# A fused attention and feed-forward layer on eight cores: attention steps spaced over more slots, weight sums staged from slot 55, first loads of X issued one by one

## The diff under test

The second tile's logits, exponential, move and PV of every group come 2 to 7 slots later, the first tile's PV 4 slots later, and the values' product 8 slots after queries and keys instead of 1. The blocks of product 3 go by the staging buffers as well, so 64 blocks are staged and 16 are built in place, where it was 48 and 32. Staging begins at slot 55 (was 69), at 0.6 slots a block (0.58), and so ends at slot 92 (was 96); its last 16 blocks use six buffers of the eight. ReLU is on ScalarE from unit 56 (was 64). The eight loads of the first super group's quarters of X, and the additions of b2 to them, are issued one every two slots instead of all at one slot. The planner takes attention's own items ("o") as ready 5 or 8 slots later.

```diff
@@ -43,7 +43,7 @@
 NW = S0 + NSUP * NCF
 SEND = S0 + 2 * NCF * NSUP
 NRING = 5
-STAGED_AT = 69
+STAGED_AT = 55
 KEPT_AT = 104
 NPIECE = len(PIECES)
 FIRST = [sum(PIECES[:p]) for p in range(NPIECE)]
@@ -71,7 +71,7 @@
 
 QK_AT = {20: 0, 28: 1, 37: 2}
 QK_AT.update({32 * (g - 1) + 3: g for g in range(XBAR - 1, NG)})
-VV_AT = {slot + 1: g for slot, g in QK_AT.items()}
+VV_AT = {slot + (1 if g < XBAR else 8): g for slot, g in QK_AT.items()}
 LOGITS_AT, PROBS_T_AT, MOVE_AT, EXP_AT, PV_AT = {}, {}, {}, {}, {}
 LOAD_AT, STATS_AT, NORM_AT, TRANS_AT, RES_LOAD_AT, B2_AT, WO_AT = {}, {}, {}, {}, {}, {}, {}
 LAGS = {}
@@ -123,13 +123,13 @@
     _base, _a = 32 * (_g - 1), 2 * _g
     for _s in range(n_seg(_a)):
         LOGITS_AT[_base + 5 + _s] = (_a, _s)
-        LOGITS_AT[_base + (16, 18, 20, 21)[_s]] = (_a + 1, _s)
-    EXP_AT[_base + 10], EXP_AT[_base + 22] = _a, _a + 1
-    MOVE_AT[_base + 13], MOVE_AT[_base + 25] = _a, _a + 1
-    PV_AT[_base + 23], PV_AT[_base + 34] = _a, _a + 1
+        LOGITS_AT[_base + (18, 20, 22, 24)[_s]] = (_a + 1, _s)
+    EXP_AT[_base + 10], EXP_AT[_base + 26] = _a, _a + 1
+    MOVE_AT[_base + 13], MOVE_AT[_base + 29] = _a, _a + 1
+    PV_AT[_base + 27], PV_AT[_base + 41] = _a, _a + 1
     _few = 2 if _a % 16 >= 4 else 3
     for _s, _e, _left in ((12, 14, _few), (14, 17, 3), (17, 19, 4),
-                          (24, 26, _few), (26, 29, 3), (29, 33, 4)):
+                          (28, 30, _few), (30, 33, 3), (33, 37, 4)):
         for _slot in range(_base + _s, _base + _e):
             LAGS[_slot] = _left
 
@@ -200,7 +200,7 @@
 
 
 def on_act(u):
-    return (4 <= u < RELU_ACT and u % 2 == 0) or u >= 64
+    return (4 <= u < RELU_ACT and u % 2 == 0) or u >= STAGED_AT + 1
 
 
 ACT_RELUS = [u for u in range(NW) if on_act(u)]
@@ -344,7 +344,7 @@
 def ready(s, m, c):
 
     if c == "o":
-        return start_of(s, 0) + (37 if m in (6, 2) else 8)
+        return start_of(s, 0) + (45 if m in (6, 2) else 13)
     if m == 3:
         return start_of(s, c) + 6
     if m == 4:
@@ -365,7 +365,7 @@
             more[e + d] = more.get(e + d, 0) + (1.25 if n_keys(J) > 1024 else 1.0)
     at, outs, stores, loads, b2s = {}, {}, {}, {}, {}
     acc, nxt, slot, empty = 0.0, 0, S0, {}
-    filled = {(0, r, h): S0 + 28 for r in range(2) for h in range(2)}
+    filled = {(0, r, h): S0 + 33 for r in range(2) for h in range(2)}
 
     def may_go(s, m, c, tiles):
         j = 7 * s + CHAINS.index(m)
@@ -426,8 +426,9 @@
                                 key=OUT_NO.get)
            for s in range(NSUP) for t in range(2) for r in range(2) for h in range(2)}
 QUARTERS = [(t, r, h) for r, h in ((0, 1), (1, 1), (1, 0), (0, 0)) for t in range(2)]
-QUARTER_AT[S0 + 12] = [(0,) + q for q in QUARTERS]
-QUARTER_B2_AT[S0 + 18] = [(0,) + q for q in QUARTERS]
+for _n, _q in enumerate(QUARTERS):
+    QUARTER_AT.setdefault(S0 + 12 + 2 * _n, []).append((0,) + _q)
+    QUARTER_B2_AT.setdefault(S0 + 16 + 2 * _n, []).append((0,) + _q)
 B2_QUARTER_NO = numbered(key for slot in sorted(QUARTER_B2_AT) for key in QUARTER_B2_AT[slot])
 
 LATE = (5, 7, 1)
@@ -461,13 +462,16 @@
 
 
 BUILDS_AT = {}
-for _n in range(3 * HALF):
-    BUILDS_AT.setdefault(STAGED_AT + int(_n * 0.58), []).append(((4, 6, 7)[_n % 3], _n // 3))
+for _n in range(4 * HALF):
+    BUILDS_AT.setdefault(STAGED_AT + int(_n * 0.6), []).append(((4, 6, 7, 3)[_n % 4], _n // 4))
 for _c in range(HALF):
-    BUILDS_AT.setdefault(KEPT_AT + int(_c * 1.4), []).extend([(3, _c), (1, _c)])
+    BUILDS_AT.setdefault(KEPT_AT + int(_c * 1.4), []).append((1, _c))
 BUILD_NO = numbered(key for slot in sorted(BUILDS_AT) for key in BUILDS_AT[slot])
 NBUILD = len(BUILD_NO)
 NSTAGE = 8
+STAGE_OF = [n % NSTAGE if n < 48 else n % 6 for n in range(4 * HALF)]
+STAGE_USES = [STAGE_OF.count(i) for i in range(NSTAGE)]
+STAGE_TURN = [STAGE_OF[:n].count(STAGE_OF[n]) for n in range(4 * HALF)]
 
 
 def granules():
...
@@ -710,14 +714,14 @@
             e.wait_ge(l_plain, 16 * 8)
 
         def staged(n):
-            i = n % NSTAGE
+            i = STAGE_OF[n]
             if i < 4:
                 return lg[:, 1024 + 256 * i:1280 + 256 * i].bitcast(BF16)
             return (pT if i < 6 else K_fm)[:, 1024 + 512 * (i % 2):1536 + 512 * (i % 2)]
 
         def stages_left(e, *places):
             for i in places:
-                e.wait_ge(l_stage[i], 16 * (3 * HALF // NSTAGE))
+                e.wait_ge(l_stage[i], 16 * STAGE_USES[i])
 
         def ws_block(m, q):
             at = (CHAINS.index(m) * 4 + q) * 128
@@ -1087,14 +1091,14 @@
                 if m == 4:
                     e.wait_ge(l_w2[PIECE_OF[c]], 16)
                     e.wait_ge(l_w2[PIECE_OF[HALF + c]], 16)
-                if m in (3, 1):
+                if m == 1:
                     e.wait_ge(s_second, TURN_DONE[TURN_CALL[NU - NCF + c]])
-                    e.wait_ge(s_build, BUILD_NO[7, c])
+                    e.wait_ge(s_build, BUILD_NO[3, c])
                     e.wait_ge(l_plain, 16 * 8)
-                    out_block = block(0, 1) if m == 3 else block(0, 0)
+                    out_block = block(0, 0)
                 else:
-                    if n >= NSTAGE:
-                        e.wait_ge(l_stage[n % NSTAGE], 16 * (n // NSTAGE))
+                    if STAGE_TURN[n]:
+                        e.wait_ge(l_stage[STAGE_OF[n]], 16 * STAGE_TURN[n])
                     out_block = staged(n)
                 x, y, op = {3: ((0, 1), (1, 1), ALU.subtract), 4: ((1, 0), (0, 0), ALU.subtract),
                             6: ((0, 0), (0, 1), ALU.add), 7: ((1, 0), (1, 1), ALU.add),
...
@@ -1515,11 +1519,10 @@
                 n = BUILD_NO[m, c] - 1
                 e.wait_ge(s_build, n + 1)
                 dst = ws_block(m, c // 4)[:, c % 4 * 512:(c % 4 + 1) * 512]
-                if m in (4, 6, 7):
-                    e.dma_start(dst, staged(n)).then_inc(l_stage[n % NSTAGE], 16)
+                if m != 1:
+                    e.dma_start(dst, staged(n)).then_inc(l_stage[STAGE_OF[n]], 16)
                 else:
-                    at = c * D + (512 if m == 3 else 0)
-                    e.dma_start(dst, W2_sb[:, at:at + 512]).then_inc(l_kept[c // 4], 16)
+                    e.dma_start(dst, W2_sb[:, c * D:c * D + 512]).then_inc(l_kept[c // 4], 16)
 
             def move_tokens(tile):
                 e.wait_ge(s_norm, tile + 1)
```

More of the change, by code:

```diff
@@ L697, in granule_given @@
             if kind == "kept":
-                e.wait_ge(l_kept[what // 4], 16 * 8)
+                e.wait_ge(l_kept[what // 4], 16 * 4)
             elif kind == "turn":
@@ L1373, in load_ring @@
                 if n is None:
-                    e.wait_ge(l_kept[i // 2], 16 * 8)
+                    e.wait_ge(l_kept[i // 2], 16 * 4)
                 else:
@@ L1377, in load_ring @@
                 if s == 0:
-                    if m in (3, 1):
-                        e.wait_ge(l_kept[q], 16 * 8)
+                    if m == 1:
+                        e.wait_ge(l_kept[q], 16 * 4)
                     elif m in (2, 5):
```

## What the kernel has to compute

```python
# x: (16, 2048, 1024); Wq, Wk, Wv: (1024, 128); Wo: (128, 1024); W1: (1024, 4096); W2: (4096, 1024)
xn = (x - mean(x)) / sqrt(var(x) + 1e-5)
# attention, causal, one head of 128
Q, K, V = xn @ Wq, xn @ Wk, xn @ Wv
attn = softmax(where(causal, -inf, Q @ K.T * 128 ** -0.5))
a = (attn @ V) @ Wo
# feed-forward
hidden = xn @ W1 + b1
imag = w_imag * sin(theta + hidden * 0.1)
phase = cos(theta) * w_real + sin(theta) * w_imag
f = relu(hidden + phase * imag * 0.1) @ W2 + b2
out = x + a + f
```

## Where the time went without the edit

| | before |
|---|---|
| time, median of 3 runs | 1034.12 us |
| the profiled execution | 1034.81 us, span 1033.3 us on core 2 |
| spans of the eight cores | 998.9 us (core 1) to 1033.3 us (core 2) |
| TensorE busy | 968.0 us, 94% |
| VectorE busy | 618.3 us, 60% |
| ScalarE busy | 489.3 us, 47% |
| mean granted TensorE clock, core 2 | 0.982 |
| mean granted TensorE clock, core 1 | 0.996 |
| HBM read, written | 160.04 MB, 31.46 MB |

### One profiled run, no edit

The page is one execution under the profiler, slowest core; times in us unless marked ns, Lnnn a source line. Parts: engine busy times, 40 slices in busy tenths (PEclk is TensorE's granted clock), DMA queues, the critical chain, the costliest instruction groups (busy, mean ns, idle before and its releaser), DMA issues.

```text
span 1033.3 us, 20039 instructions; the slowest of 8 cores (998.9 to 1033.3 us)
## 1 busy us (share of the span) xinstructions
PE 968.0 (94%) x5613; PEld 518.4 (50%) x5613; DVE 618.3 (60%) x1362; ACT 489.3 (47%) x804; POOL 120.5 (12%) x146
## 2 busy tenths in 40 slices
PE   8999899889948999997999999999999999999997
PEld 7666566556624344543444454545454454544443
DVE  5666766655616465782647656684738756474655
ACT  2345435545615556552555555553545554355420
POOL 6600000000004000010200110020200211010200
PEclk9999999999979999998999999999999999999999
DMA  9999944995996545699656876577976869589932
GB/s 182 173 181 174 180 99 129 209 254 129 203 180 191 148 101 125 166 206 207 200 156 196 217 214 177 178 208 195 198 204 187 243 193 166 150 264 238 317 118 82
DMA packets 129738, 189.50 MB, mean 183 GB/s; under 512 B 66144, under 2 KB 80608, under 8 KB 129632
## 3 DMA queue, kind: packets, MB, share of 16 engines
q1 hardware_dynamic: 97520, 83.32, 34.7%
q10 hardware_dynamic: 23184, 82.88, 28.5%
q0 software_dynamic: 8928, 22.02, 13.3%
HBM read 160.04 MB, written 31.46 MB: 185 GB/s over the span
## 4 chain that ended last, share of the span: by engine, by line
PE 64%; DMA 18%; DVE 6%; issue 5%; ACT 3%; SPq 2%; POOL 1%; DVEq 0%; ACTq 0%; POOLq 0%
PE psW L803 23%; PE psO L836 22%; DMA pT<-pr 9%; PE psO L973 7%; PE psW L860 6%; DMA stack<-w 3%; PE psA L872 3%; DMA stack<-xn_tm 2%; DMA out<-stack 2%; DMA ws<-lg 1%; PE psA L927 1%; PE psA L882 1%; PE psA L898 1%; SPq L1519 1%; DVE stack L1078 1%
## 5 line engine op out<-in xcount | busy, mean ns | idle before, releaser
L803 PE MATMUL psW<-stack,W_sb 128*128 128x512 bf16 x1536 | 392.3, 380 | 23.0 <-DMA stack<-xn_tm 13.5
L836 PE MATMUL psO<-stack 128*128 128x512 bf16 x1248 | 329.2, 384 | 1.4 <-DVE X L1126 1.2
L803 PEld LDWEIGHTS psW<-stack,W_sb 128*128 128x128 bf16 x1536 | 149.5, 98 | 207.1 <-issue 33.2
L836 PEld LDWEIGHTS psO<-stack 128*128 128x128 bf16 x1248 | 122.0, 99 | 143.3 <-issue 8.3
L1078 DVE SCALAR_TENSOR_TENSOR stack<-stack,Rp_sb,psW 128x512 f32<-128x512 bf16 x96 | 71.6, 746 | 148.1 <-ACT stack L1290 147.9
L860 PE MATMUL psW<-stack,W_sb 128*128 128x256 bf16 x976 | 125.6, 274 | 15.1 <-DVE u L1063 13.9
L1290 ACT ACTIVATE ss<-psW,ph_sb 128x512 bf16<-128x512 f32 x96 | 65.9, 687 | 149.9 <-PE psW L803 145.4
L973 PE MATMUL psO<-stack 128*128 128x512 bf16 x512 | 127.7, 384 | 4.3 <-DMA stack<-w 3.5
L1290 ACT ACTIVATE stack<-psW,ph_sb 128x512 bf16<-128x512 f32 x96 | 66.2, 689 | 133.0 <-PE psW L803 132.9
L1078 DVE SCALAR_TENSOR_TENSOR u<-ss,Rp_sb,psW 128x512 f32<-128x512 bf16 x96 | 71.5, 745 | 92.8 <-ACT ss L1290 92.0
L860 PEld LDWEIGHTS psW<-stack,W_sb 128*128 128x128 bf16 x976 | 94.2, 98 | 49.3 <-issue 22.5
(11 more groups left out here) (92 smaller groups left out, 740.6 us busy)
## 6 DMA issues: line engine op xcount, KB each, us to landing
stack<-ws ACTq DMA_DIRECT2D x156, 512.0 KB, 5.3
X<-x SPq DMA_DIRECT2D x32, 512.0 KB, 7.0
out<-X SPq DMA_DIRECT2D x52, 256.0 KB, 3.4
X<-x SPq DMA_DIRECT2D x40, 256.0 KB, 5.5
W_sb<-ws SPq DMA_DIRECT2D x12, 512.0 KB, 10.3
W_sb<-w POOLq DMA_DIRECT2D x20, 256.0 KB, 17.0
stack<-w POOLq DMA_DIRECT2D x20, 256.0 KB, 32.7
X<-b2rep POOLq DMA_DIRECT2D x8, 512.0 KB, 9.5
```

What stands on the lines that cost most here:

```text
L803: mm = e.matmul(psW[w % 2][:], w1_block(c, k), xs[s % 2][:, :, k, :], start=(k == 0), stop=(k == NCD - 1), skip_group_check=True)
L836: mm = e.matmul(psO[2 * PIPE[s, m] + t][:], lhs[:, t * 128:(t + 1) * 128], rhs, start=(c == 0), stop=(c == LAST_OF[m]), skip_group_check=True)
```

## Expected

TensorE, busy for 968.0 of 1033.3 us, was taken to set the end, so only its waits and the clock lost after them could be won. The terms summed to 24 us, taken as 18: 1016 us, range 1000 to 1034.

## Timing with the edit

Run time went down by 0.84%.

| | before | after |
|---|---|---|
| time, median of 20 runs | 1033.98 us | 1023.48 us |
| ratio after/before | | 0.9916 (95% interval 0.9888 to 0.9945) |
| the profiled execution | 1034.81 us | 1014.75 us, span 1013.2 us on core 1 |
| spans of the eight cores | 998.9 to 1033.3 us | 998.6 to 1013.2 us |
| TensorE busy, slowest core | 968.0 us | 961.1 us |

A forecast was written before the change was run, and what follows sets the result against it.

The forecast's parts named there:

- the first two terms of the sum: TensorE's waits for transposed tokens (8 us back, some 4 us of clock) and for `pT` (8 us, 2 us of clock).
- Step one: Start of the wide units: of TensorE's 13.5 us wait for group 5's transposed tokens, 8 us back, some 4 of clock.
- Step two: Attention: TensorE waits 12.4 us for `pT` in five places; later PV gives 8 us back and 2 us of clock.
- Step three: TensorE's 8.5 and 13.9 us waits for VectorE's hidden value: may save 4 us; more narrow-unit staging costs about 2 us.
- Step five: Whole kernel: the terms sum to 24 us, taken as 18 since another core can be slowest, with waits partly elsewhere.
- a small term: TensorE's waits for VectorE's hidden value: thinner logits and loads may save 4 us, more staged blocks take about 2 back.
- The strongest way to slower: Staging from slot 55 meets W2 loads; VectorE stands at buffers, TensorE lacks items: 1045 us; 0.07 for over 2% slower.

## Looking back

### Why the prediction was right in its mechanism and wrong in its size

The forecast was 1016 us, a gain of 18 us or 1.75%. The time is 1023.48 us, a gain of 0.84% (0.55 to 1.12%), or about 9 us: within the range given, the direction right, the gain a little under half of what was said. The step that failed is the size of the first two terms of the sum, 12 us for the transposed tokens and 10 us for the moved probabilities, 22 of the 24 us: they were read from one core of one execution, the slowest. By themselves these two parts measured 7.0 us or less and 6.3 us. A cost that the sum put at nothing, a new late wait of 1.3 to 7.0 us on five of eight cores, came on top.

**The main cause of the gain, shown.** The kernel before lost time to transposing DMAs that landed late: the moves of the normalised tokens and of the probabilities. The change gives them room. With all 50 of them replaced by plain copies of the same bytes, the old slots took 0.9718 of the time before and the new slots 0.9721. In four runs of each the slowest core took 1003.4 and 1002.9 us, and the cores' mean was 999.3 and 997.5 us. So once the moves are quick the change gains some 2 us of the mean and nothing that can be measured of the slowest core (0.5 us, where up to 4 would be hidden), and most of its gain comes from making room around slow moves. One reserve: such a kernel leaves the transposition out, so its attention and wide units work on other numbers. In the profiled executions TensorE's waits for the probabilities fell from 9.85 us a core to 0.24, and those for the tokens from 6.15 to 0.21.

**Step one: the wait for the tokens at the first wide unit, "8 of 13.5 us back, and 4 us of clock".** The mechanism was right. With the new staging alone this wait was zero on every core, and the first wide unit started at 291.0 us instead of 296.1, in the mean of the cores. Half as many stores stood around the token moves (11 instead of 22), which landed in 5.4 us instead of 15.1 on the slowest cores. The size was that of one core: 13.5 us was the worst of eight, the mean was 6.15, and in two other kernels with the old staging it was 2.66 and 2.29. Instead of 12 us the time fell by 7.0 us with the staging alone by its ratio (0.9932), but by 4.5 us by the medians of all its runs and by 0.8 us without the longest ones; the cores' mean fell by 2 to 4 us. Its size stays open; it was under 12 us by each of these.

**Step two: the wait for the probabilities, "8 us and 2 of clock".** The mechanism was right: the wait all but vanished, more than was forecast. Alone, attention's new slots gave a ratio of 0.9939, 6.3 us instead of the 10 forecast, and 2 to 4 us of the cores' mean. The forecast took 12.4 us of one core, where the mean of eight was 9.85, and missed what the new slots cost, see step four.

**Step three: VectorE's hidden value, "4 us saved, 2 us paid for more staging".** This term failed as a whole. All of TensorE's waits for the hidden value together were 23.9 us a core before and 24.7 after, in the profiled executions, a loss of 0.8 us instead of a gain of 2. The narrow units' part did fall, from 14.7 to 12.5 us, and the part of the change that was to cost 2 us there brought it: it was 12.3 us with the staging alone and 14.0 with attention's new slots alone. The wide units' part grew from 9.2 to 12.2 us, of which 2.5 us are the new late waits. Between 310 and 410 us the slowest core has four of 1.5 to 2.0 us where there were three of 1.4 to 2.1.

**Step four, which the prediction did not have: a new wait.** The second tile's exponential and move come four slots later. In the last super group that puts the transposing move (issued at 910.4 us on the slowest core) just ahead of the stores of X's quarters (922.8 us). There the DMA engines were full (share 1.20) but moved 110 GB/s, the move took 19.8 us to land and the stores 16.6, and the loads behind them went out at 940.0. The sum in X stood 6.56 us in VectorE's order, the hidden value came behind it, and TensorE waited 7.0 us and then had a clock of 0.66 for 10 us. Five of eight cores had such a wait of 1.3 to 7.0 us at 941 to 954 us, and the two worst hit, with 7.0 and 5.0 us, were the two slowest cores of that execution.

Attention's new slots alone show it too (7.1 us at 961 us on the slowest core). The kernel before and the staging alone do not, nor does the change with plain copies, where the same stores landed in 5.6 us. That the transposing form is needed for it is thus shown, by one profiled execution of each kernel. The distance in the queue speaks for the new slots as the other condition: from the issue of the last move to that of the first of these stores it was 20.8 to 27.6 us on the eight cores before, and 12.4 to 15.1 us after; on one core of before the move took 19.1 us, too, but its stores, 27.6 us behind it, landed in 4.8 us. Whether the weight loads that the same queue issues between the move and the stores have a part in it stays open; neither was moved by itself.

With the new slots such a wait also came earlier, in another form: 3.9 us at 450 us on the slowest core with the whole change, and 6.0 us at 797 us on one core with the new slots alone. There VectorE stood 6.05 and 9.40 us for a transposing move of tokens to leave its buffer, ahead of the hidden value in its order.

**Step five: adding up.** The prediction took the waits of the slowest core in one execution as what every execution has, and cut the sum of 24 us to 18 for the other cores. It should have cut more. The mean of the eight cores was 1022.5 us in that execution, but 1016.8 us in 27 others of the same kernel. In the profiled executions TensorE's waits of all kinds fell from 51.8 to 37.6 us a core and its busy time, which holds the loss of clock, from 963.9 to 959.5 us (of 6 us of clock forecast); that is 19 us, as is the difference of the two executions' means (1022.5 and 1003.8 us), but about twice what many executions show. The two parts alone gave 0.61 and 0.68% by their ratios, 1.29% together, and the whole change 0.84%. With intervals of 0.3 to 0.4% on each that is no clear difference, so it is not shown that they fail to add up. The third part, the spread loads of X, was forecast inside a small term and was worth nothing alone (ratio 1.0, 0.9948 to 1.0052).

**The strongest way to slower** (VectorE stuck at the staging buffers in the earlier stretch, too few items for TensorE) did not come. The staging began at 136.8 us instead of 168.7, as forecast, and the wait in the narrow units did not grow.

### What to carry to other kernels

Before a wait in the profile of one core is turned into a gain, read the same wait on all cores: here 13.5 us was 6.15 in the mean and nothing on two cores. And read the time of many executions beside it, as the profiled one can be far from them (here 1022.5 us in the mean of its cores, where 27 others had 1016.8). When a late DMA is the releaser, ask of what kind it is and try the kernel with a plain copy of the same bytes; that one edit, 2.8% here, estimates what rescheduling around it could bring, if the numbers that such a kernel works on don't matter to the time. And when a slow move is shifted to give its consumer room, look at what the same queue issues behind its new place.

### What the runs showed of the hardware

- A transposing DMA beside ordinary traffic could hold its whole surroundings up. Around the last 512 KB move of the probabilities the DMA engines showed a share of 1.20 and 110 GB/s, and 256 KB stores behind it took 16.6 us. With a plain copy of the same bytes the share in the same 10 us (920 to 930) was 0.98 at 240 GB/s, and the stores took 5.6 us. The Trainium skill, in "DMA: Bandwidth & Descriptors", section "Latency and other measured facts", gives 261 GB/s as the effective rate of a transposing DMA with a non-contiguous middle dimension. This move, 512 KB in 19.8 us, came to 26 GB/s from issue to landing; that time holds its long issue and the traffic beside it, so it is not the same measure, and no run here shows the move alone.
- Its issue is not free either: a move of probabilities took the SyncE queue 1.5 us in the median and up to 10.41 us on the eight cores of after, where plain copies of the same bytes took 0.49 us in the median and at most 0.77 (up to 3.03 in the kernel before with plain copies). What stands behind it in that queue is issued later: on the slowest core of after the next load went out at 917.89 us, when the issue from 910.41 had lasted 7.39 us.
- Most of the scatter between cores that do the same work was gone without these moves. The standard deviation of the eight spans in a run was 9.3 and 10.5 us before in two sets of runs, 7.0 us with the change, and 2.4 us in the kernel before with plain copies (four runs). With the plain copies the mean granted clock over the cores rose from 0.990 to 0.995.
